# Second layer of a two-layer transformer kernel: sink gate as a sigmoid on ScalarE, values scaled by the bare exponential, relu and square on ScalarE, biased stream sum on GpSimd

## The diff under test

In the second layer the sink gate becomes one sigmoid on ScalarE, where there was an exponential, an addition and a reciprocal. The values are multiplied by the exponential itself; its sum's reciprocal goes into the factor of the output instead. The two functions, and VectorE's reduction of the exponentials within a partition, move from the start of a turn to the end of the turn before. Relu moves to ScalarE, which also squares for the high part, while VectorE squares for the low part. GpSimd adds the gated projection bias (computed once, a seventh row of the modulation) to the stream ahead of time, and VectorE adds the gated projection to that in one step. The q and k products of the stream come after the output products, the sums and statistics of the next norm come earlier, and in the first layer the low-rank products come ahead of the spread of the route weights. The core of the diff (semaphore and buffer declarations, and moves that only follow from these, are left out):

```diff
-                    ((7, 0), lambda: spread_out(i, p, 3)),
-                    ((7, 0), lambda: spread_out(i, p, 4)),
+                    ((7, 4), lambda: spread_out(i, p, 3)),
+                    ((7, 4), lambda: spread_out(i, p, 4)),
                 ]
             def u_hi(i):
-                wait_reuse(act, s["up"], i * 2 * FT)
                 for q in (0, 2, 1, 3):
+                    wait_reuse(act, s["gate" if q < 2 else "up"], i * 2 * FT - 1 + q % 2)
                     act.wait_ge(s["umul"], i * 4 + q + 1)
...
-                dve.wait_ge(s["spreadc"], i * 5 + 5)
+                dve.wait_ge(s["spreadc"], i * 5 + 3)
...
-                    ((7, 0), lambda: spread_weight(i, 0)),
-                    ((7, 1), lambda: spread_weight(i, 1)),
-                    ((7, 2), lambda: low_rank_in(i, p)),
+                    ((7, 0), lambda: low_rank_in(i, p)),
+                    ((7, 4), lambda: spread_weight(i, 0)),
+                    ((7, 4), lambda: spread_weight(i, 1)),
...
-                    pool.wait_ge(s["py"], i3 + 1)
-                    pool.wait_ge(s["x_back"], i3 * 16 + 16)
-                    xb = xbs[:, r, :, :]
-                    pool.tensor_tensor(xb, xb, ot[:, :, :].rearrange("p (k a) d -> p k (a d)", k=KT), ALU.add).then_inc(s["attn"], 1)
...
+                    pool.wait_ge(s["x_back"], i2 * 16 + 16)
+                    pool.wait_ge(s["cur"], i2 + 1)
+                    xb = xbs[:, r2, :, :]
+                    pool.tensor_tensor(xb, xb, bc(curs[:, r2, 6 * KT:7 * KT].unsqueeze(2), [P, KT, T]), ALU.add).then_inc(s["xb"], 1)
...
-                    act.wait_ge(s["clip"], i2 + 1)
-                    for a in range(2):
-                        act.activation(ecs[:, r2, a, :, :], cs[:, :, a, :], ACT.Exp, scale=(-1.0, 1.0)[a]).then_inc(s["ex"], 1)
+                if 1 in live:
+                    tokens_down(i1, r1, range(KT))
...
+                    act.wait_ge(s["s1"], i1 + 1)
+                    wait_reuse(act, s["s3t"], i1)
+                    act.copy(fl[:, :], flow_ps[0][:, :]).then_inc(s["s1c"], 1)
...
-                    act.wait_ge(s["k2"], i3 + 1)
-                    act.copy(kh[:, :, :], xk[:, :, :]).then_inc(s["k2h"], 1)
+                if 1 in live:
+                    act.wait_ge(s["clip"], i1 + 1)
+                    act.activation(sas[:, r1, :, :], cs[:, :, 0, :], ACT.Sigmoid).then_inc(s["sa"], 1)
+                    act.activation(ecs[:, r1, :, :], cs[:, :, 1, :], ACT.Exp).then_inc(s["ex"], 1)
+                if 3 in live:
+                    act.wait_ge(s["xk"], i3 + 1)
+                    act.wait_ge(s["kl"], i3 + 1)
+                    for m in range(KT):
+                        act.wait_ge(s["k_ps"], i3 * KT + m + 1)
+                        act.activation(dx[:, m, :], mix_ps[m][:, :], ACT.Relu).then_inc(s["relu"], 1)
+                    act.wait_ge(s["relu"], i3 * KT + KT)
+                    act.activation(kh[:, :, :], dx[:, :, :], ACT.Square).then_inc(s["k2h"], 1)
...
+            dve.tensor_tensor(mod[:, :, 6 * KT:7 * KT], mod[:, :, GA * KT:(GA + 1) * KT],
+                              bc(pb[:, :].unsqueeze(1), [P, NS, KT]), ALU.mult).then_inc(s["gp"], 1)
...
-                    dve.tensor_reduce(es[:, :], ecs[:, r2, 1, :, :].rearrange("p t h -> p h t"), AX.X, ALU.add).then_inc(s["es"], 1)
+                    dve.wait_ge(s["ex"], i2 + 1)
+                    dve.wait_ge(s["v"], i2 * 2 + 2)
+                    vv = vs[:, r2, :, :].rearrange("p t (h d) -> p (t h) d", d=HD)
+                    dve.tensor_tensor(vv, vv, bc(ecs[:, r2, :, :].rearrange("p t h -> p (t h)").unsqueeze(2), [P, TT * H, HD]),
+                                      ALU.mult).then_inc(s["vc"], 1)
+                if 3 in live:
+                    norm_presum_squares(dve, ln3, i3)
                 if 0 in live:
                     norm_apply(dve, ln0, i, x, qkv_ps)
                 if 2 in live:
-                    v, ec = vs[:, r2, :, :], ecs[:, r2, :, :, :]
-                    dve.wait_ge(s["ex"], i2 * 2 + 2)
-                    dve.tensor_scalar(sa1[:, :, :], ec[:, 0, :, :], 1.0, None, ALU.add).then_inc(s["sa1"], 1)
-                    dve.wait_ge(s["esum"], i2 + 1)
-                    dve.reciprocal(rs[:, :], out_ps[1][:, 0:H]).then_inc(s["rs"], 1)
-                    dve.wait_ge(s["rs"], i2 + 1)
-                    dve.scalar_tensor_tensor(out=sc[:, :, :], in0=ec[:, 1, :, :], scalar=float(T),
-                                             in1=bc(rs[:, :].unsqueeze(1), [P, TT, H]), op0=ALU.mult, op1=ALU.mult).then_inc(s["sc"], 1)
-                    dve.wait_ge(s["sa1"], i2 + 1)
-                    dve.reciprocal(sa1[:, :, :], sa1[:, :, :]).then_inc(s["sar"], 1)
-                    dve.wait_ge(s["sc"], i2 + 1)
-                    dve.wait_ge(s["v"], i2 * 2 + 2)
-                    vv = v.rearrange("p t (h d) -> p (t h) d", d=HD)
-                    dve.tensor_tensor(vv, vv, bc(sc[:, :, :].rearrange("p t h -> p (t h)").unsqueeze(2), [P, TT * H, HD]),
-                                      ALU.mult).then_inc(s["vc"], 1)
+                    dve.wait_ge(s["sa"], i2 + 1)
+                    dve.tensor_tensor(fg[:, :, :], sas[:, r2, :, :], sis[:, r2, :, 0, :], ALU.mult).then_inc(s["fg"], 1)
+                if 2 in live:
+                    dve.wait_ge(s["kv_ps"], i2 + 1)
+                    dve.tensor_tensor(kv[:, :, :], out_ps[0][:, 0:D].rearrange("p (g c) -> p g c", g=KT),
+                                      bc(bd[:, :].unsqueeze(1), [P, KT, P]), ALU.mult).then_inc(s["kv"], 1)
                 if 0 in live:
                     dve.wait_ge(s["h0"], i * KT + KT)
                     dve.wait_ge(s["hh"], i * KT + KT)
                     dve.tensor_tensor(hl[:, :, :], h0[:, :, :], hh[:, :, :].bitcast(F32), ALU.subtract).then_inc(s["hl"], 1)
                 if 3 in live:
-                    norm_presum_squares(dve, ln3, i3)
-                if 2 in live:
-                    dve.wait_ge(s["sar"], i2 + 1)
-                    dve.tensor_tensor(fo[:, :, :], sa1[:, :, :], sis[:, r2, :, 0, :], ALU.mult).then_inc(s["fo"], 1)
-                if 3 in live:
                     norm_stats(dve, ln3, i3, sums3_ps)
                 if 2 in live:
-                    dve.wait_ge(s["kv_ps"], i2 + 1)
-                    dve.tensor_tensor(kv[:, :, :], out_ps[0][:, 0:D].rearrange("p (g c) -> p g c", g=KT),
-                                      bc(bd[:, :].unsqueeze(1), [P, KT, P]), ALU.mult).then_inc(s["kv"], 1)
+                    dve.wait_ge(s["esum"], i2 + 1)
+                    dve.reciprocal(rs[:, :], out_ps[1][:, 0:H]).then_inc(s["rs"], 1)
+                    dve.wait_ge(s["fg"], i2 + 1)
+                    dve.wait_ge(s["rs"], i2 + 1)
+                    dve.scalar_tensor_tensor(out=fo[:, :, :], in0=fg[:, :, :], scalar=float(T),
+                                             in1=bc(rs[:, :].unsqueeze(1), [P, TT, H]), op0=ALU.mult, op1=ALU.mult).then_inc(s["fo"], 1)
+                if -1 in live:
+                    norm_presum_squares(dve, ln0, ja)
...
-                    for m in range(KT):
-                        dve.wait_ge(s["k_ps"], i3 * KT + m + 1)
-                        last = dve.tensor_scalar(dx[:, m, :], mix_ps[m][:, :], 0.0, None, ALU.max)
-                    last.then_inc(s["relu"], 1)
-                    dve.wait_ge(s["relu"], i3 + 1)
+                    dve.wait_ge(s["relu"], i3 * KT + KT)
                     dve.wait_ge(s["kl"], i3 + 1)
                     dve.tensor_tensor(xk[:, :, :], dx[:, :, :], dx[:, :, :], ALU.mult).then_inc(s["k2"], 1)
+                if 1 in live:
+                    dve.wait_ge(s["ex"], i1 + 1)
+                    dve.tensor_reduce(es[:, :], ecs[:, r1, :, :].rearrange("p t h -> p h t"), AX.X, ALU.add).then_inc(s["es"], 1)
...
+                    dve.wait_ge(s["xb"], i2 + 1)
                     for m in range(KT):
                         dve.wait_ge(s["proj"], i2 * KT + m + 1)
-                        last = dve.tensor_scalar(ot[:, 2 * m:2 * m + 2, :].rearrange("p a d -> p (a d)"), out_ps[m][:, :],
-                                                 pb[:, m:m + 1], curs[:, r2, GA * KT + m:GA * KT + m + 1], ALU.add, ALU.mult)
-                    last.then_inc(s["py"], 1)
+                        dve.scalar_tensor_tensor(out=xbs[:, r2, m, :], in0=out_ps[m][:, :],
+                                                 scalar=curs[:, r2, GA * KT + m:GA * KT + m + 1], in1=xbs[:, r2, m, :],
+                                                 op0=ALU.mult, op1=ALU.add).then_inc(s["attn"], 1)
...
+                    pe.wait_ge(s["es"], i2 + 1)
+                    wait_reuse(pe, s["attn"], i2 * KT)
+                    pe.matmul(out_ps[1][:, 0:H], ones, es[:, :], start=True, stop=True).then_inc(s["esum"], 1)
...
-                if 0 in live:
-                    pe.wait_ge(s["hl"], i + 1)
-                    qk_products(i, range(KT))
...
+                        if g == 1:
```

(78 more changed lines are left out.)

3 lines of the change are left out of this document (removed).

## The computation

```python
# second layer, attention: h = layernorm(x) * (1 + ca) + sa, 16 heads of 16
q, k = sigmoid(q), sigmoid(k)
sink_incoming   = 1 / sum((q + EPS) * (k.sum(tokens) + EPS), -1)
source_outgoing = 1 / sum((k + EPS) * (q.sum(tokens) + EPS), -1)
conserved_sink   = sum((q + EPS) * ((k * source_outgoing).sum(tokens) + EPS), -1) + EPS
conserved_source = clip(sum((k + EPS) * ((q * sink_incoming).sum(tokens) + EPS), -1) + EPS, -1, 1)
v_comp = v * softmax(conserved_source, over tokens) * n
out = (q * sink_incoming) @ (k.T @ v_comp) * sigmoid(conserved_sink)
x = x + ga * (out @ proj_w.T + proj_b)
# second layer, feed-forward: x = layernorm(x) * (1 + cb) + sb, mixed with the token before
r = sigmoid(xr @ W_r); k = xk @ W_k
x = x + gb * r * (relu(k) ** 2 @ W_v)
```

## Baseline

| | us |
|---|---|
| median of 3 runs | 2408.17 (2407.04 to 2411.99) |
| the profiled execution, its own time | 2414.26 |
| its span | 2412.5 |
| TensorE (PE) busy | 2145.8 (89%) |
| VectorE (DVE) busy | 1493.8 (62%) |
| ScalarE (ACT) busy | 1041.8 (43%) |
| GpSimd (POOL) busy | 648.7 (27%) |

### One profiled run, no edit

How to read it: one execution, slowest core, us unless ns; L and a number is a source line. 1 busy time by engine, 2 the same in 40 slices (tenths; PEclk the granted TensorE clock), 3 DMA queues, 4 the chain that set the end, 5 groups by cost and what they waited for, 6 DMA issues and landing times. The chain is left out here.

```text
span 2412.5 us, 32092 instructions
## 1 busy us (share of the span) xinstructions
PE 2145.8 (89%) x11280; PEld 1739.3 (72%) x11280; DVE 1493.8 (62%) x2681; ACT 1041.8 (43%) x1654; POOL 648.7 (27%) x460
## 2 busy tenths in 40 slices
PE   4599999999999999999999999956888888888875
PEld 4477787777787877887787787845777677767653
DVE  1656666666666666666666666523576777777764
ACT  1434444444444443344444444314555554554522
POOL 0033232333333332332323333320122222232211
PEclk9799999999999999999999999977899999999987
DMA  3100000000000000000000000010101111010010
GB/s 105 64 1 10 10 18 11 9 18 11 10 18 11 10 18 11 10 10 10 19 10 10 19 10 9 10 46 22 36 27 45 36 36 44 27 44 36 18 36 18
DMA packets 16607, 55.46 MB, mean 23 GB/s; under 512 B 3232, under 2 KB 3744, under 8 KB 16160
## 3 DMA queue, kind: packets, MB, share of 16 engines
q10 hardware_dynamic: 11520, 41.95, 4.9%
q1 hardware_dynamic: 4896, 11.06, 1.4%
HBM read 36.23 MB, written 16.78 MB: 22 GB/s over the span
## 5 line engine op out<-in xcount | busy, mean ns | idle before, releaser
L459 POOL TENSOR_TENSOR a_silu<-a_silu,a_route_w_spread 128x512 f32<-128x512 f32 x128 | 171.7, 1341 | 613.8 <-ACT a_silu L388 613.8
L388 ACT ACTIVATE a_silu<-a_bank 128x512 f32<-128x512 f32 x256 | 152.6, 596 | 302.4 <-PE a_bank L847 275.3
L463 POOL TENSOR_TENSOR a_act_sum<-a_silu 128x512 f32<-128x512 f32 x128 | 178.3, 1393 | 232.8 <-DVE a_silu L712 232.8
L400 ACT CAST a_act_sum_hi<-a_act_sum 128x512 fp32r<-128x512 f32 x128 | 79.1, 618 | 256.8 <-POOL a_act_sum L463 255.3
L708 DVE TENSOR_TENSOR a_act_lo<-a_silu,a_act_hi 128x512 fp32r<-128x512 f32 x128 | 131.3, 1026 | 50.2 <-ACT a_act_hi L392 50.2
L718 DVE TENSOR_TENSOR a_act_sum_lo<-a_act_sum,a_act_sum_hi 128x512 fp32r<-128x512 f32 x128 | 87.8, 686 | 105.7 <-ACT a_act_sum_hi L400 105.6
L704 DVE TENSOR_TENSOR a_silu<-a_bank,a_silu 128x512 f32<-128x512 f32 x128 | 88.1, 688 | 80.8 <-PE a_bank L52 69.1
L845 PE MATMUL a_bank<-a_u_hi,a_B_hi 128*128 128x512 f32 x256 | 108.5, 424 | 11.9 <-ACT a_silu L388 11.9
L712 DVE TENSOR_TENSOR a_silu<-a_bank,a_silu 128x512 f32<-128x512 f32 x128 | 87.5, 684 | 40.5 <-PE a_bank L847 39.0
L1104 POOL TENSOR_TENSOR b_mix_k_lo<-b_mix_k,b_mix_k_hi 128x1024 fp32r<-128x1024 f32 x16 | 42.5, 2653 | 258.9 <-ACT b_mix_k_hi L1235 258.9
L50 PE MATMUL a_bank<-a_h_hi,a_Wg_hi 128*128 128x512 f32 x256 | 111.3, 435 | 0.0
(11 more groups left out here) (328 smaller groups left out, 6166.3 us busy)
## 6 DMA issues: line engine op xcount, KB each, us to landing
a_x<-in_x ACTq DMA_DIRECT2D x16, 512.0 KB, 3.4
mid<-a_x ACTq DMA_DIRECT2D x16, 512.0 KB, 2.7
b_x<-mid ACTq DMA_DIRECT2D x16, 512.0 KB, 3.3
b_x_back<-mid ACTq DMA_DIRECT2D x16, 512.0 KB, 3.3
out<-b_x_back ACTq DMA_DIRECT2D x16, 512.0 KB, 2.8
m_w<-in_wmod SPq DMA_DIRECT2D x2, 1536.0 KB, 7.8
a_x<-in_Wc SPq DMA_DIRECT2D x1, 512.0 KB, 4.6
a_x<-in_Wg SPq DMA_DIRECT2D x1, 512.0 KB, 3.2
```

What stands on the lines that cost most here:

```text
L388: act.activation(sg[:, j, :], gate_ps[:, :], ACT.Silu).then_inc(s["silu"], 1)
L459: pool.tensor_tensor(sg[:, 1, :], sg[:, 1, :], rwbs[:, p, 1, :], ALU.mult).then_inc(s["sw"], 1)
L463: pool.tensor_tensor(cb[:, :], sg[:, 0, :], sg[:, 1, :], ALU.add).then_inc(s["comb"], 1)
```

## Expected

It took TensorE, working and waiting in order, as the second layer's limit. Gains of 49 us in full turns, 5 in draining turns and 6 in the first layer made 60, slightly reduced: 2352 us, range 2326 to 2386.

## Measured

Run time went down by 2.5%.

The changed kernel takes 2348.18 us (median of 4 runs, 2347.61 to 2348.95), the kernel before 2408.53 us. The ratio is 0.9748, with a 95% interval of 0.9731 to 0.9765: 60 us less.

What follows compares the result with a forecast made beforehand.

Steps and rivals of the forecast that it cites:

- The four waits: Second layer, full turn: TensorE's waits for token copies, scaled values, squares' sum and low r mix, together 5.5 us, all acted on.
- The rival, less work on VectorE: Theory B of the experiments: a turn is shorter because VectorE has 3.5 us less to do; no chance given.
- The new wait: Second layer: output products wait for norm statistics, which VectorE's 2.06 us low part of h precedes; 1 to 2 us.
- The slower outcome: VectorE and ScalarE hold h back, TensorE waits 6 us or more each turn: about 2420 us; slower given 0.08.
- 5 us at the end: Draining turns of the second layer, where latency rules, should give about 5 us.
- 6 us in the first layer: Earlier u halves may remove half of the 11.9 us that TensorE waits there, 6 us.
- the main term: Second layer's full turns: net 3.8 us a turn over some 13 turns, 49 us.
- the early stream sum: Second layer: the sum leaves GpSimd's slow step after the projection, so squares come earlier; that wait is 0.8 us.
- The forecasts for the late stream sum and for the values behind the sum: Theory A for these two undone parts: about 2381 us (2365 to 2395) and about 2363 us (2356 to 2374).

## Looking back

### Why the prediction was right, and where its sum was off

**The main cause.** In a full turn of the second layer TensorE was idle for 6.0 us before the change and is for 1.8 us after it; the turn went from 44.0 to 39.4 us. Over eleven full turns that makes 50 of the 66 us between the two profiled executions (by the medians the gain is 60 us). The four waits that the prediction named (copied tokens 1.5, scaled values 1.2, squares' sum 0.8, low part of the r mix 2.0 us) are gone from the trace of the changed kernel, and 1.7 us of new small ones took their place. Putting parts back one at a time brought time back: with the narrow sums of the next norm behind the r products again the kernel took 2366.3 us, with ScalarE's gate and exponential back at the start of the turn, and relu back on VectorE, 2359.3 us, with the values scaled after the exponentials' sum 2390.0 us, and with the stream sum on GpSimd behind the projection 2406.5 us, against 2348.2 us with the whole change.

**The rival, less work on VectorE.** VectorE's busy time in a turn fell from 31.8 to 28.2 us, 3.5 us beside the 4.6 us that the turn lost, so it could have been the cause. It isn't: with the stream sum back on GpSimd VectorE worked for 28.4 us in a turn, as after the change, and the kernel took 2406.5 us; with relu put back on VectorE it worked for 29.6 us, and the kernel took 2337.7 us (2331.7 to 2350.3), not more than with relu on ScalarE.

**The new wait.** The prediction charged 1 to 2 us for output products that now follow close on the norm statistics. The trace shows 8.8 us in ten turns for that, 0.9 us each, just under the charge, and with 0.4 us for the stream sum and 0.3 us for the receptance, which it did not name, 1.6 to 1.7 us in all. The total was near, though by another way: the 2.06 us operation of VectorE that it was built on takes 1.23 us after the change. The slower outcome that it warned of, TensorE held up for 6 us a turn by a late normed input h, did not come: no wait for h itself is among its waits in the ten turns.

**The terms of the sum.** For a turn it forecast 5.5 us of waits gone less the new ones, 3.8 us, and that came so. A fifth wait, which it did not list, went too, 0.4 us a turn (before, ten turns, 1804.56 to 2244.63 us: total us, times, longest):

```profile
PE b_bank L137 <- DVE b_shift_gap L1324: 4.0, 10, 0.4
```

Another 0.4 us is busy time, which makes 4.6 us. It forecast 13 turns, 49 us; there are eleven full ones, and they gave 484.1 - 433.8 = 50.3 us. It forecast 5 us at the end; from the last full turn on, 167.9 us became 160.5, 7.4 us less, though the time behind the start of the very last projection's step is the same (45.5 and 45.4 us). It left out the turns that fill the pipeline, which gave 6.4 us (from 163.5 to 157.2). It forecast 6 us in the first layer, and that step was wrong: the expert output product at its end starts at 1595.15 instead of 1597.00 us, 1.9 us earlier, and the 11.9 us wait in front of the u products became 11.1 us in front of the next gate products. Together these are 66 us between the two profiled executions; the profiled one of before was 5.7 us above its median of 2408.5. So the main term rests on the right mechanism, but that the sum of 60 us met the measured 60 us is in part luck: too many turns against too little for each, and a first layer that did not come against filling turns that were left out.

**What the prediction did not see.** It treated the four waits as independent, and priced the early stream sum as the smallest, 0.8 us a turn. Put back alone, the four parts cost 18 + 11 + 42 + 58 = 129 us, twice the gain of 60. (The 11 us are for the gate and the exponential, in a kernel that also has relu back on VectorE; against the kernel with relu alone put back they are 22 us.) The stream sum shows both sides of it. Made early alone in the old order it gained nothing: 2418.5 us, ratio 1.0033 (1.0012 to 1.0054). Taken away in the new order it cost 58 us, because ScalarE's square and VectorE's squares' sum now stand early in their engines' order, and what follows them waits with them: ScalarE stood idle for 4.21 us there. So the early sum gained nothing by itself, and the new order gained almost nothing without it (ratio 0.9986).

The other thing is TensorE's clock. Ten turns before the change had 38.0 us of busy time each and ten after it 37.6. With relu on VectorE nine turns had 36.6 (eight at a granted clock of 1.00 36.4, one at 0.96 38.2), and with the late stream sum nine had 39.5 (eight at 0.92 39.9, one at 1.00 36.5), for the same products. Of the 4.7 us that the late stream sum added to a turn, 1.9 were busy time. The forecasts for the late stream sum and for the values behind the sum, which counted waits only or nearly so, were 26 and 27 us too low for this reason and for waits that came along.

**Relu on ScalarE.** The prediction gave it no price. In the changed kernel relu stands behind the 1.28 us table load on ScalarE, the stream sum on VectorE ends later, and TensorE waits 0.4 us a turn for it; with relu on VectorE that wait is gone. What it cost the kernel is not shown: with relu on VectorE the median was 10 us lower, but the single runs, 2331.7 to 2350.3 us, lie on both sides of the changed kernel's 2348.2. The Trainium skill, page "ScalarE: Activation LUTs", section "Rules for kernel authors", says to use VectorE for relu, for its speed by element, which it gives for bf16. The trace does not show that speed for the fp32 relu here: one took 0.69 us on VectorE, and the pair 1.07 us on ScalarE.

### What to carry to other kernels

Where several engines work through fixed orders, list the waits of the limiting engine in one full turn, and for each the last engine before it; removing one alone may give nothing while another still holds the same step, so judge them together and test by putting each back. An operation moved off a busy engine is worth only what it frees on the path: relu fitted a 4.2 us gap of VectorE, and with relu in that gap the kernel was not slower. Count the limiting engine's busy time apart from its waits, since the same products take longer at a lower granted clock (in turns of the changed kernel, 36.5 us at 1.00 and 38.1 us at a mean of 0.96).

### What the runs showed of the hardware

TensorE's granted clock fell in full turns, and did not always fall at the same place. One turn of the changed kernel, and the same steps of a turn with relu on VectorE, by stretch (columns as for the turns):

```profile
1909.20:1915.00 5.80, 5.69 (x39) 4.51 (x41) 5.77 (x9) 3.56 (x8) 3.94 (x1) 1.00 0.01 3
...
1918.00:1921.00 3.00, 2.13 (x19) 1.92 (x19) 1.79 (x5) 2.95 (x4) 1.27 (x1) 1.00 0.14 29
1921.00:1924.50 3.50, 3.50 (x18) 3.32 (x19) 3.36 (x9) 0.70 (x1) 2.62 (x2) 0.60 0.32 125
```

```profile
2055.20:2061.00 5.80, 5.80 (x42) 4.86 (x44) 5.77 (x9) 3.49 (x8) 3.95 (x1) 1.00 0.00 0
...
2064.00:2067.00 3.00, 2.13 (x19) 1.92 (x19) 1.79 (x5) 2.95 (x4) 1.26 (x1) 1.00 0.13 25
2067.00:2070.00 3.00, 3.00 (x22) 2.78 (x23) 2.89 (x8) 0.70 (x1) 2.18 (x2) 1.00 0.37 150
```

TensorE did the same in the middle stretch, 2.13 us of work in 3.00, and the clock then fell to 0.60, mostly the 1.2 GHz level, in one and stayed at 2.4 GHz in the other. The first had waited 0.1 us more at the start of the turn. A turn at a mean clock of 0.96 had some 1.6 us more of busy time than one at 1.00 (38.1 against 36.5 us in the changed kernel), and 1.8 us more with relu on VectorE (38.2 against 36.4 us). Fewer waits did not always go with fewer falls: before the change, with 6.0 us of idle time in a turn, nine of ten turns had a mean clock of 0.96; with the late stream sum eight of nine turns, with 3.4 to 5.3 us of idle time, had 0.92, and the ninth, with 5.3 us, stayed at 1.00. What decides on a single fall stays open. Of the 4.6 us that a turn lost by the change 0.4 us are TensorE's busy time; how much of the gain would be left at a fixed clock stays open too.

VectorE and GpSimd held each other up. VectorE's low part of h took 2.06 us where GpSimd's sum overlapped it and 1.23 us where it did not, and with the early stream sum alone VectorE's scaling of the values, 1.16 us in the kernel before, took 2.22 us behind a GpSimd sum of 1.26 us that had started 0.13 us earlier. The Trainium skill, page "SBUF — State Buffer", section "SBUF: two separate sides", says that a VectorE operation with two SBUF inputs and a GpSimd operation that reads SBUF share one pair of ports, and that the later one is blocked until the first is done. The trace agrees: 2.22 us is about the 1.13 us that were left of GpSimd's sum and a scaling of 1.16 us.
